# Two graph layers on one core: three-term products with their high terms first, and five instruction orders rewritten

## Chip, cores and metric

The kernel runs on one core of a Trainium2 chip. The metric is the device time of one execution in microseconds (us), as the median over runs. The engines are PE (TensorE), ACT (ScalarE), DVE (VectorE), POOL (GpSimd) and SP (SyncE, which here only issues transfers).

## The reference, cut to what matters

```python
# x: (128, 128, 512) float32, adj: (128, 128, 128) int32, all weights 512 x 512
def L0(x, adj):                                  # weight, wq, wk
    out, q, k = x @ weight, x @ wq, x @ wk
    alpha = einsum('bno,bmo->bnm', q, k)
    alpha = softmax(maximum(alpha, 0) * (adj != 0), axis=1)
    return einsum('bnm,bmo->bno', alpha, out)
def L1(x, adj):                                  # 16 heads of 32
    q, k, v = heads(x @ Wq + bq), heads(x @ Wk + bk), heads(x @ Wv + bv)
    s = einsum('bhqd,bhkd->bhqk', q, k) / sqrt(32)
    p = softmax(where(adj[:, None] == 0, -inf, s), axis=-1)
    return einsum('bhqk,bhkd->bhqd', p, v).reshape(b, s, 512) @ Wo + bo
x = layernorm(x + L0(x, adj))
x = layernorm(x + L1(x, adj))
```

## The kernel before

**Split numbers.** Every factor of a product is held as a sum of two float16 parts, a high part (HI) and the rest (LO). A product takes three matmuls into one PSUM bank: HI times HI, HI times LO and LO times HI. For each result that becomes a factor again, ACT reads the bank and writes the high part, and then DVE reads the bank and the high part and writes the low part (`lo_part`, L665). So a low part is always one ACT and one DVE instruction behind the matmuls.

**Tiles.** The 128 images go in 32 groups of 4 (GB). A group of the first layer is `t` (x times A, with A = wq wk^T made once; 4 jobs of 12 matmuls of 512 columns), `alpha` (2 jobs of 24 matmuls of 128 columns), the softmax (`p0`), `z` (4 jobs of 12 matmuls of 128 columns), `g` (the dense layer, one job of 12 matmuls of 512 columns for each image) and the first layer norm (`norm0`). `y_parts` splits its result, and `yT` turns it with a DMA transpose. The second layer is `q` and `k` (4 jobs each), `v` (one per image), `S` (the scores of one image, 48 small matmuls into four banks), `sm`, `exp`, `rc`, `nm` and `P` (16 softmax steps of a group, each of four heads), `pT` (a DMA transpose of each), `PV` (12 small matmuls each, four of them fill `pv_bank`), `o` (the result of an image, split into oT), `fin` (the output projection, 12 matmuls of 512 columns), `norm1` and its store.

**Order.** Nothing is scheduled at run time. Each engine has a list of steps (`PE_ORDER` and so on), which is one period of the pipeline; a step is (what, index, age), and `schedule` repeats the list once for each group, the age saying how many groups back the step belongs. Each engine takes its steps strictly in that order and waits on semaphores: `f_full` counts finished PE jobs, `f_hi` the high parts that ACT wrote, `f_free` the jobs whose bank DVE has read, `ohi_ready` and `o_ready` the two parts of `o`, `p0_ready` the images of `p0`.

**Banks.** Seven PSUM banks (RING) are handed out in turn to PE's jobs in their order; `S` takes four at once. A job waits until the one seven turns before it has been read by DVE (`ring_free`); for `S` that is the `sm` step of each bank. `pv_bank` is the eighth.

**Waits that the change touches.** `fin` waits for `o_ready`, the low part, before its first matmul; `alpha` and `g` wait for `f_free` of the last `t` and the last `z`; `z` waits until all four images of p0 are there. In each of them the three terms of a slice stand together (`split_product`, L413).

Of the kernel before, what the change touches and what calls it, by code (L numbers as in the profile page):

```python
# [12 lines left out]
P = 128  # L13
# [5 lines left out]
KT = 4  # L19
# [17 lines left out]
OT_BUFS = 2  # L37
# [12 lines left out]
]  # L50
ACT_ORDER = [
# [11 lines left out]
]  # L63
DVE_ORDER = [
# [13 lines left out]
]  # L78
POOL_ORDER = [
    ("nm", 15, 2), ("fin", 1, 2), ("residual1", 1, 1), ("nm", 0, 1), ("nm", 1, 1), ("nm", 2, 1), ("nm", 3, 1),  # L80
    ("fin", 2, 2), ("nm", 4, 1), ("residual1", 2, 1), ("nm", 5, 1), ("g", 0, 0), ("residual1", 3, 1), ("g", 1, 0),
    ("y_parts", 0, 0), ("g", 2, 0), ("y_parts", 1, 0), ("g", 3, 0), ("y_parts", 2, 0), ("y_parts", 3, 0),
    ("nm", 6, 1), ("nm", 7, 1), ("nm", 8, 1), ("fin", 3, 2), ("nm", 9, 1), ("nm", 10, 1), ("nm", 11, 1),
    ("nm", 12, 1), ("nm", 13, 1), ("nm", 14, 1), ("fin", 0, 1), ("residual1", 0, 0),
]
SP_ORDER = [
# [5 lines left out]
]  # L92

# [13 lines left out]
def taken(what, k, size):  # L107
    if what in IMAGE_STEPS:
        return k < size
    if what in PAIR_STEPS:  # L110
        return 2 * k < size
    if what in SOFTMAX_STEPS:
        return k < QUADS * size
    return True


def schedule(order, sizes):
    ages = [age for _, _, age in order]
    return [(what, k, p - age) for p in range(min(ages), len(sizes) + max(ages)) for what, k, age in order
            if 0 <= p - age < len(sizes) and taken(what, k, sizes[p - age])]  # L120
# [6 lines left out]
def graph_layers(nc, x, adj, w0, wq0, wk0, wq, bq, wk, bk, wv, bv, wo, bo, out):  # L127
# [4 lines left out]
        schedule(order, sizes) for order in (PE_ORDER, ACT_ORDER, DVE_ORDER, POOL_ORDER, SP_ORDER))  # L132
# [15 lines left out]
    def image(g, k):  # L148
        return first[g] + k
# [11 lines left out]
    with ExitStack() as ctx:  # L161
# [247 lines left out]
        def _(pe):  # L409
            def split_product(bank, left, right, k, of, last_inc=None):  # L410

                for n, (a, b) in enumerate([(HI, HI), (HI, LO), (LO, HI)]):
                    mm = pe.matmul(bank, left(a), right(b), start=(k == 0 and n == 0), stop=(k == of - 1 and n == 2))  # L413
                return mm

# [24 lines left out]
            def step(what, k, g):  # L440
# [25 lines left out]
                elif what == "alpha":  # L466
                    if k == 0:
                        pe.wait_ge(f_free, freed(g, "t", KT - 1))
                    bank = bank_for()
                    for n in range(2):  # L470
                        b = 2 * k + n
                        tok = slice(b * P, (b + 1) * P)
                        for t in range(KT):
                            mm = split_product(bank[:, n * P:(n + 1) * P], lambda p: xT[:, b, p, t, :], lambda p: bT[:, p, t, tok], t, KT)
# [3 lines left out]
                elif what == "z":  # L478
                    if k == 0:
                        pe.wait_ge(p0_ready, image(g, sizes[g]))  # L480
                        pe.wait_ge(xlo_ready, image(g, sizes[g]))
                    bank = bank_for()
                    for n in range(sizes[g]):
                        mm = split_product(bank[:, n * P:(n + 1) * P], lambda p: x_p[:, n, p, k * P:(k + 1) * P], lambda p: p0[:, p, n, :], 0, 1)
                    mm.then_inc(f_full, 1)
                elif what == "g":
                    if k == 0:
                        pe.wait_ge(f_free, freed(g, "z", KT - 1))
                        if g == 0:
# [51 lines left out]
                elif what == "fin":  # L541
                    pe.wait_ge(o_ready, image(g, k + 1))
                    if g == 0:
                        pe.wait_ge(w_split, WO_READY)
                    bank = bank_for()
                    for t in range(KT):
                        mm = split_product(bank[:, :], lambda p: oT[:, k % OT_BUFS, p, t, :], lambda p: W_O[:, p, t, :], t, KT)
                    mm.then_inc(f_full, 1)
# [345 lines left out]
```

## Time and profile before

| | |
|---|---|
| median of 3 runs | 2512.26 us (2509.77 to 2512.34) |
| the profiled execution | 2509.52 us, of which its span is 2507.7 us |
| PE matmuls | 2421.3 us busy (97%), 24648 instructions |
| DVE | 2093.6 us (83%) |
| ACT | 1959.3 us (78%) |
| POOL | 1267.1 us (51%) |
| granted TensorE clock | 0.995 of full speed |

The profile describes one execution. A busy share is that of the whole span, so it hides which wait ends last in one stretch; the profile's views of waits and of instructions in order of time show that.

### The profile page before, as it was taken

Reading aid. Unit: us, or ns where it says so; the run is one execution under the profiler, and the core shown is the slowest. Engines: PE = TensorE matmul, PEld = TensorE weight load, DVE = VectorE, ACT = ScalarE, POOL = GpSimd, SP = SyncE. Lnnn points to the kernel's source line nnn. Section 1 sums busy time; section 2 is a strip of 40 time slices with the busy share of each in tenths; the row PEclk is TensorE's granted clock in tenths of the full one; section 3 lists DMA queues with packets and bytes.
Section 4 is the critical chain, followed back from the end, with each engine's and each line's share of the span. In section 5 each row is a group of like instructions: output and inputs, shape, how many; then the busy total and the mean of one; then the engine's idle time right before and its main releaser. Section 6 shows DMA issues by size and latency. Waiting matters only on the chain.

```text
span 2507.7 us, 70006 instructions
## 1 busy us (share of the span) xinstructions
PE 2421.3 (97%) x24648; PEld 1247.3 (50%) x24648; DVE 2093.6 (83%) x7508; ACT 1959.3 (78%) x6286; POOL 1267.1 (51%) x1800
## 2 busy tenths in 40 slices
PE   8899999999999999999999999999999999999996
PEld 4444555544555545555445555445555445554452
DVE  5688888888888888888888888888888888888887
ACT  4578777878877888778787778788778787787877
POOL 0255554455554455554555544554544555545555
PEclk9999999999999999999999999999999999999998
DMA  6266655566665566555666556655556665665646
GB/s 175 63 115 119 129 113 110 116 125 119 119 121 100 113 132 123 107 119 112 117 124 125 113 111 113 127 119 121 115 107 112 134 119 106 120 113 116 130 89 119
DMA packets 888046, 293.22 MB, mean 117 GB/s; under 512 B 834832, under 2 KB 851216, under 8 KB 887696
## 3 DMA queue, kind: packets, MB, share of 16 engines
q1 hardware_dynamic: 887696, 288.75, 59.0%
q8 instruction: 196, 3.21, 0.6%
q14 instruction: 154, 1.26, 0.2%
HBM read 49.55 MB, written 33.55 MB: 33 GB/s over the span
## 4 chain that ended last, share of the span: by engine, by line
PE 64%; DVE 9%; POOL 9%; ACT 7%; issue 5%; DMA 5%; SPq 1%; ACTq 0%; POOLq 0%; DVEq 0%
PE ring L413 59%; ACT e L639 3%; POOL y_p L851 3%; PE pv_bank L538 3%; DVE sm L800 3%; DMA yT<-y_p 2%; DMA pT<-p_p 2%; PE ring L524 2%; POOL ln L845 2%; DVE ln L782 2%; DVE y_sb L779 2%; POOL yb L867 1%; ACT p_p L649 1%; ACT y_sb L611 1%; POOL ln L847 1%
## 5 line engine op out<-in xcount | busy, mean ns | idle before, releaser
L855 POOL TENSOR_TENSOR e<-e,einv 128x512 f32<-128x512 f32 x512 | 585.1, 1153 | 968.4 <-DVE einv L811 968.0
L639 ACT ACTIVATE e<-sm,nmax 128x128 f32<-128x128 f32 x2048 | 789.9, 388 | 7.8 <-DVE nmax L800 7.8
L800 DVE CUSTOM_DVE_ANT_0 sm<-ring,maskb 128x128 f32<-128x128 f32 x2048 | 460.7, 281 | 35.3 <-PE ring L524 35.2
L665 DVE SCALAR_TENSOR_TENSOR p_p<-e,p_p 128x512 f16<-128x512 f32 x512 | 445.8, 876 | 48.9 <-ACT p_p L649 44.8
L649 ACT ACTIVATE p_p<-e 128x512 f16<-128x512 f32 x512 | 314.2, 621 | 184.0 <-DMA pT<-p_p 141.3
L413 PE MATMUL ring<-W_O,oT 128*128 128x512 f16 x1536 | 357.0, 383 | 36.4 <-DVE oT L665 35.8
L639 ACT ACTIVATION_READ_ACCUMULATOR e<-sm,nmax 128x1 f32 x2048 | 386.1, 189 | 0.0
L413 PE MATMUL ring<-yT,W_Q 128*128 128x512 f16 x1536 | 347.4, 379 | 12.2 <-DMA yT<-y_p 10.9
L413 PE MATMUL ring<-W_V,yT 128*128 128x512 f16 x1536 | 348.9, 380 | 4.6 <-DMA yT<-y_p 4.6
L413 PE MATMUL ring<-xT,W_A 128*128 128x512 f16 x1536 | 347.5, 379 | 0.3 <-DMA xT<-x_p 0.3
L413 PE MATMUL ring<-W,bT 128*128 128x512 f16 x1536 | 342.0, 379 | 2.0 <-DVE bT L665 2.0
L413 PE MATMUL ring<-yT,W_K 128*128 128x512 f16 x1536 | 341.9, 379 | 0.0
L413 PEld LDWEIGHTS ring<-W_O,oT 128*128 128x128 f16 x1536 | 148.1, 98 | 218.3 <-DVE oT L665 42.1
L413 PEld LDWEIGHTS ring<-yT,W_Q 128*128 128x128 f16 x1536 | 145.7, 98 | 196.2 <-issue 25.7
L413 PEld LDWEIGHTS ring<-yT,W_K 128*128 128x128 f16 x1536 | 149.1, 98 | 184.0 <-issue 7.5
L413 PEld LDWEIGHTS ring<-W_V,yT 128*128 128x128 f16 x1536 | 149.1, 98 | 180.4 <-DMA yT<-y_p 5.5
L413 PEld LDWEIGHTS ring<-W,bT 128*128 128x128 f16 x1536 | 147.7, 98 | 179.2 <-DVE bT L665 2.4
L413 PEld LDWEIGHTS ring<-xT,W_A 128*128 128x128 f16 x1536 | 144.8, 98 | 174.6 <-DMA xT<-x_p 2.2
L611 ACT ACTIVATE y_sb<-y_sb,ln 128x512 f32<-128x512 f32 x128 | 104.1, 814 | 154.2 <-POOL ln L847 154.1
L788 DVE SCALAR_TENSOR_TENSOR qk<-ring,bqk,qk 128x512 f16<-128x512 f32 x256 | 181.5, 743 | 37.9 <-ACT qk L583 37.6
L867 POOL TENSOR_TENSOR yb<-y_sb,bo_all 128x512 f32<-128x512 f32 x128 | 178.4, 1394 | 52.4 <-DVE z_sb L820 52.4
L581 ACT ACTIVATE bT<-ring 128x512 f16<-128x512 f32 x256 | 151.3, 591 | 56.1 <-PE ring L413 46.7
(84 smaller groups left out, 3335.1 us busy)
## 6 DMA issues: line engine op xcount, KB each, us to landing
x_sb<-in_x SPq DMA_DIRECT2D x128, 256.0 KB, 2.7
out_x<-z_sb SPq DMA_DIRECT2D x128, 256.0 KB, 2.9
adj_i<-in_adj SPq DMA_DIRECT2D x32, 256.0 KB, 2.9
pT<-p_p SPq DMA_TRANSPOSE x512, 3.3
xT<-x_p SPq DMA_TRANSPOSE x128, 2.9
yT<-y_p SPq DMA_TRANSPOSE x128, 2.9
y_sb<-in_L_gnn_wq SPq DMA_DIRECT2D x1, 1024.0 KB, 5.5
yb<-in_L_gnn_wk SPq DMA_DIRECT2D x1, 1024.0 KB, 7.9
```

The source lines that it names most:

```text
L413: mm = pe.matmul(bank, left(a), right(b), start=(k == 0 and n == 0), stop=(k == of - 1 and n == 2))
L538: mm = pe.matmul(pv_bank[h * DH:(h + 1) * DH, quad * P:(quad + 1) * P], v_p[:, a, n, cols], pT[:, softmax(g, k) % PT_BUFS, b, h, :], start ...
L581: i = act.activation(dst, src, ACT.Copy, scale=scale)
L611: act.activation(y_sb[:, k, :], y_sb[:, k, :], ACT.Identity, bias=ln0[:, k, 10:11], scale=ln0[:, k, 9:10]).then_inc(y_ready, 1)
L639: act.activation(e1[:, softmax(g, k) % E_BUFS, h, :], sm[:, softmax(g, k) % SM_BUFS, h, :], ACT.Exp, scale=-1.0, bias=nmax[:, softmax(g, k ...
L649: act.activation(p_p[:, softmax(g, k) % P_BUFS, HI, :], e1[:, softmax(g, k) % E_BUFS, :, :].rearrange("p h m -> p (h m)"), ACT.Copy, scale ...
L665: return dve.scalar_tensor_tensor(out=dst, in0=src, scalar=scale, in1=hi, op0=ALU.mult, op1=ALU.subtract)
L788: dve.scalar_tensor_tensor(out=qk[:, n, LO, k, 0:toks], in0=front_bank(g, what, k)[:, 0:toks], scalar=bqk[:, n, k:k + 1], in1=qk[:, n, HI, ...
L800: last = dve.tensor_tensor_reduce(out=sm[:, softmax(g, k) % SM_BUFS, h, :], in0=s_bank(g, n, quad)[:, h * P:(h + 1) * P], in1=maskb[:, n, ...
L851: pool.tensor_tensor(y_p[:, k, LO, :], y_sb[:, k, :], y_p[:, k, HI, :], ALU.subtract).then_inc(ylo_ready, 1)
L855: pool.tensor_tensor(e1[:, n, :, :], e1[:, n, :, :], einv[:, n, :].unsqueeze(2).to_broadcast([P, 4, P]), ALU.mult).then_inc(e_normed, 1)
L867: pool.tensor_tensor(yb[:, k, :], y_sb[:, k, :], bo_all[:, :], ALU.add).then_inc(yb_ready, 1)
```

## The change

Three things are changed; the arithmetic, the number of matmuls of each kind, the tiles and the buffers stay.

1. `split_product` is taken apart for `alpha`, `g` and `fin`. First come the two terms of every slice that need no new low part (`high_terms`, 8 matmuls for four slices), then the four with it (`low_term`). The high terms wait for the high part alone (`f_hi`, or `ohi_ready`), the low terms for the low part (`f_free`, or `o_ready`); for `g` there is such a wait for each slice. `z` waits for p0 image by image.
2. All five order lists are new. Each holds the same steps; they stand in another order, and some are turned over the end of the list with an age changed by one.
3. `schedule` takes a second list that can order the last steps. All five are empty, so it changes nothing.

The lists, cut to the lines that the text speaks of (the rest is in the same manner):

```diff
 PE_ORDER = [
...
-    ("t", 3, 0), ("fin", 2, 2), ("alpha", 0, 0), ("alpha", 1, 0), ("v", 1, 1), ("v", 2, 1), ("z", 0, 0), ("z", 1, 0),
-    ("z", 2, 0), ("z", 3, 0), ("PV", 12, 2), ("PV", 13, 2), ("PV", 14, 2), ("PV", 15, 2), ("S", 2, 1), ("g", 0, 0),
-    ("g", 1, 0), ("fin", 3, 2), ("g", 2, 0), ("g", 3, 0), ("v", 3, 1), ("PV", 0, 1), ("PV", 1, 1), ("PV", 2, 1),
-    ("PV", 3, 1), ("S", 3, 1), ("fin", 0, 1), ("v", 0, 0), ("q", 0, 0), ("k", 0, 0), ("k", 1, 0), ("k", 2, 0),
-    ("PV", 4, 1), ("PV", 5, 1), ("PV", 6, 1), ("PV", 7, 1), ("q", 1, 0), ("k", 3, 0), ("q", 2, 0), ("q", 3, 0),
...
+    ("t", 3, 0), ("S", 1, 1), ("fin", 2, 2), ("alpha", 0, 0), ("alpha", 1, 0), ("v", 1, 1), ("v", 2, 1), ("z", 0, 0),
+    ("z", 1, 0), ("z", 2, 0), ("z", 3, 0), ("PV", 12, 2), ("PV", 13, 2), ("PV", 14, 2), ("PV", 15, 2), ("S", 2, 1),
+    ("g", 0, 0), ("fin", 3, 2), ("g", 1, 0), ("g", 2, 0), ("g", 3, 0), ("v", 3, 1), ("PV", 0, 1), ("PV", 1, 1),
+    ("PV", 2, 1), ("PV", 3, 1), ("S", 3, 1), ("fin", 0, 1), ("v", 0, 0), ("q", 0, 0), ("q", 1, 0), ("k", 0, 0),
+    ("PV", 4, 1), ("PV", 5, 1), ("PV", 6, 1), ("PV", 7, 1), ("k", 1, 0), ("q", 2, 0), ("k", 2, 0), ("k", 3, 0),
...
 ACT_ORDER = [
...
-    ("y_parts", 0, 0), ("P", 5, 1), ("norm0", 1, 0), ("y_parts", 1, 0), ("norm0", 2, 0), ("y_parts", 2, 0),
-    ("o", 0, 1), ("norm0", 3, 0), ("y_parts", 3, 0), ("v", 3, 1), ("exp", 8, 1), ("x_parts", 0, -1),
...
+    ("exp", 11, 2), ("P", 9, 2), ("v", 0, 1), ("x_parts", 1, 0), ("q", 0, 1), ("exp", 12, 2), ("k", 0, 1),
+    ("o", 1, 2), ("P", 10, 2), ("x_parts", 2, 0), ("q", 1, 1), ("x_parts", 3, 0), ("P", 11, 2), ("exp", 13, 2),
...
+    ("exp", 5, 1), ("exp", 6, 1), ("exp", 7, 1), ("norm0", 0, 0), ("y_parts", 0, 0), ("norm1", 2, 2), ("P", 4, 1),
+    ("norm0", 1, 0), ("P", 5, 1), ("y_parts", 1, 0), ("norm0", 2, 0), ("y_parts", 2, 0), ("v", 3, 1), ("o", 0, 1),
+    ("norm0", 3, 0), ("y_parts", 3, 0), ("exp", 8, 1), ("x_parts", 0, -1), ("P", 6, 1), ("exp", 9, 1), ("P", 7, 1),
+    ("exp", 10, 1), ("P", 8, 1), ("norm1", 3, 2),
...
 DVE_ORDER = [
...
-    ("P", 3, 1), ("sm", 8, 1), ("rc", 5, 1), ("sm", 9, 1), ("g", 0, 0), ("g", 1, 0), ("sm", 10, 1), ("fin", 3, 2),
-    ("g", 2, 0), ("P", 4, 1), ("rc", 6, 1), ("rc", 7, 1), ("sm", 11, 1), ("g", 3, 0), ("o", 0, 1), ("P", 5, 1),
-    ("fin", 0, 1), ("P", 9, 1), ("rc", 11, 1), ("x_parts", 1, -1), ("k", 0, 0), ("P", 10, 1), ("q", 0, 0),
...
+    ("sm", 8, 1), ("rc", 5, 1), ("g", 0, 0), ("rc", 6, 1), ("fin", 3, 2), ("sm", 9, 1), ("g", 1, 0), ("sm", 10, 1),
+    ("g", 2, 0), ("g", 3, 0), ("P", 4, 1), ("sm", 11, 1), ("rc", 7, 1), ("P", 5, 1), ("v", 3, 1), ("o", 0, 1),
+    ("rc", 8, 1), ("P", 6, 1), ("sm", 12, 1), ("rc", 9, 1), ("x_parts", 0, -1), ("sm", 13, 1), ("P", 7, 1),
+    ("rc", 10, 1), ("P", 8, 1), ("mask_size", 0, 0), ("sm", 14, 1), ("sm", 15, 1), ("v", 0, 0), ("mask", 0, 0),
+    ("q", 0, 0), ("P", 9, 1), ("rc", 11, 1), ("q", 1, 0), ("fin", 0, 1), ("x_parts", 1, -1), ("k", 0, 0),
...
 POOL_ORDER = [
...
-    ("fin", 2, 2), ("nm", 4, 1), ("residual1", 2, 1), ("nm", 5, 1), ("g", 0, 0), ("residual1", 3, 1), ("g", 1, 0),
-    ("y_parts", 0, 0), ("g", 2, 0), ("y_parts", 1, 0), ("g", 3, 0), ("y_parts", 2, 0), ("y_parts", 3, 0),
...
+    ("nm", 2, 1), ("residual1", 2, 1), ("nm", 3, 1), ("fin", 2, 2), ("nm", 4, 1), ("nm", 5, 1), ("residual1", 3, 1),
+    ("g", 0, 0), ("g", 1, 0), ("y_parts", 0, 0), ("g", 2, 0), ("y_parts", 1, 0), ("g", 3, 0), ("y_parts", 2, 0),
+    ("y_parts", 3, 0), ("nm", 6, 1), ("fin", 3, 2), ("nm", 7, 1), ("nm", 8, 1), ("nm", 9, 1), ("nm", 10, 1),
...
 SP_ORDER = [
-    ("pT", 12, 1), ("adj", 0, -2), ("pT", 13, 1), ("norm1", 0, 1), ("adjT", 0, -1), ("pT", 14, 1), ("pT", 15, 1),
-    ("pT", 0, 0), ("norm1", 1, 1), ("pT", 1, 0), ("pT", 2, 0), ("load", 0, -2), ("load", 1, -2), ("load", 2, -2),
-    ("pT", 3, 0), ("load", 3, -2), ("yT", 0, -1), ("yT", 1, -1), ("yT", 2, -1), ("yT", 3, -1), ("pT", 4, 0),
...
+    ("load", 0, -2), ("pT", 2, 0), ("pT", 3, 0), ("load", 1, -2), ("norm1", 2, 1), ("yT", 0, -1), ("yT", 1, -1),
+    ("yT", 2, -1), ("yT", 3, -1), ("pT", 4, 0), ("load", 2, -2), ("pT", 5, 0), ("pT", 6, 0), ("pT", 7, 0),
...
+    ("pT", 10, 0), ("xT", 3, -2), ("pT", 11, 0), ("pT", 12, 0), ("norm1", 0, 0), ("adj", 0, -3),
...
```

The code of PE:

```diff
@@ -407,11 +419,24 @@
 
         @block.tensor
         def _(pe):
-            def split_product(bank, left, right, k, of, last_inc=None):
-
-                for n, (a, b) in enumerate([(HI, HI), (HI, LO), (LO, HI)]):
+            BOTH_READY, NEW_LEFT, NEW_RIGHT = (
+                ((HI, HI), (HI, LO), (LO, HI)), ((HI, HI), (HI, LO), (LO, HI)), ((HI, HI), (LO, HI), (HI, LO)))
+
+            def split_product(bank, left, right, k, of):
+
+                for n, (a, b) in enumerate(BOTH_READY):
                     mm = pe.matmul(bank, left(a), right(b), start=(k == 0 and n == 0), stop=(k == of - 1 and n == 2))
                 return mm
+
+            def high_terms(bank, left, right, k, of, terms):
+
+                for n, (a, b) in enumerate(terms[:2]):
+                    pe.matmul(bank, left(a), right(b), start=(k == 0 and n == 0), stop=False)
+
+            def low_term(bank, left, right, k, of, terms):
+
+                a, b = terms[2]
+                return pe.matmul(bank, left(a), right(b), start=False, stop=(k == of - 1))
 
 
             pe.wait_ge(consts_ready, 1)
@@ -465,32 +490,49 @@
                     mm.then_inc(f_full, 1)
                 elif what == "alpha":
                     if k == 0:
-                        pe.wait_ge(f_free, freed(g, "t", KT - 1))
+                        pe.wait_ge(f_hi, his_done(g, "t", KT - 1))
                     bank = bank_for()
-                    for n in range(2):
+
+                    def scores(part, n):
                         b = 2 * k + n
                         tok = slice(b * P, (b + 1) * P)
                         for t in range(KT):
-                            mm = split_product(bank[:, n * P:(n + 1) * P], lambda p: xT[:, b, p, t, :], lambda p: bT[:, p, t, tok], t, KT)
+                            mm = part(bank[:, n * P:(n + 1) * P], lambda p: xT[:, b, p, t, :], lambda p: bT[:, p, t, tok], t, KT, NEW_RIGHT)
+                        return mm
+
+                    for n in range(2):
+                        scores(high_terms, n)
+                        if k == 0 and n == 0:
+                            pe.wait_ge(f_free, freed(g, "t", KT - 1))
+                        mm = scores(low_term, n)
                     mm.then_inc(f_full, 1)
                     if g == 0 and 2 * k + 2 == sizes[0]:
                         bias_product()
                 elif what == "z":
+                    bank = bank_for()
                     if k == 0:
-                        pe.wait_ge(p0_ready, image(g, sizes[g]))
                         pe.wait_ge(xlo_ready, image(g, sizes[g]))
-                    bank = bank_for()
                     for n in range(sizes[g]):
+                        if k == 0:
+                            pe.wait_ge(p0_ready, image(g, n + 1))
                         mm = split_product(bank[:, n * P:(n + 1) * P], lambda p: x_p[:, n, p, k * P:(k + 1) * P], lambda p: p0[:, p, n, :], 0, 1)
                     mm.then_inc(f_full, 1)
                 elif what == "g":
-                    if k == 0:
-                        pe.wait_ge(f_free, freed(g, "z", KT - 1))
-                        if g == 0:
-                            pe.wait_ge(w_split, W0_READY)
+                    if k == 0 and g == 0:
+                        pe.wait_ge(w_split, W0_READY)
                     bank = bank_for()
+
+                    def dense(part, t):
+                        return part(bank[:, :], lambda p: bT[:, p, t, k * P:(k + 1) * P], lambda p: W_0[:, p, t, :], t, KT, NEW_LEFT)
+
                     for t in range(KT):
-                        mm = split_product(bank[:, :], lambda p: bT[:, p, t, k * P:(k + 1) * P], lambda p: W_0[:, p, t, :], t, KT)
+                        if k == 0:
+                            pe.wait_ge(f_hi, his_done(g, "z", t))
+                        dense(high_terms, t)
+                    for t in range(KT):
+                        if k == 0:
+                            pe.wait_ge(f_free, freed(g, "z", t))
+                        mm = dense(low_term, t)
                     mm.then_inc(f_full, 1)
                 elif what in ("q", "k"):
                     if k == 0:
@@ -539,12 +581,19 @@
                                            pT[:, softmax(g, k) % PT_BUFS, b, h, :], start=(m == 0), stop=(m == 2))
                     mm.then_inc(pv_done, 1)
                 elif what == "fin":
-                    pe.wait_ge(o_ready, image(g, k + 1))
+                    pe.wait_ge(ohi_ready, image(g, k + 1))
                     if g == 0:
                         pe.wait_ge(w_split, WO_READY)
                     bank = bank_for()
+
+                    def dense(part, t):
+                        return part(bank[:, :], lambda p: oT[:, k % OT_BUFS, p, t, :], lambda p: W_O[:, p, t, :], t, KT, NEW_LEFT)
+
                     for t in range(KT):
-                        mm = split_product(bank[:, :], lambda p: oT[:, k % OT_BUFS, p, t, :], lambda p: W_O[:, p, t, :], t, KT)
+                        dense(high_terms, t)
+                    pe.wait_ge(o_ready, image(g, k + 1))
+                    for t in range(KT):
+                        mm = dense(low_term, t)
                     mm.then_inc(f_full, 1)
 
             run_steps(pe_steps, step)
```

## Rows read from the trace of the kernel before

**Rows 1.** The page, part 1: busy time, share and instructions of each engine.

```profile
PE 2421.3 (97%) x24648; PEld 1247.3 (50%) x24648; DVE 2093.6 (83%) x7508; ACT 1959.3 (78%) x6286; POOL 1267.1 (51%) x1800
```

**Rows 2.** Waits of PE over the span: total us, times, longest us.

```profile
PE ring L413 <- DVE oT L665: 35.8, 36, 3.0
```

**Rows 3.** The same, from 210.5 to 2337 us.

```profile
PE ring L413 <- DVE oT L665: 24.1, 28, 1.1
PE ring L413 <- DMA yT<-y_p: 10.3, 19, 1.6
PE ring L413 <- DVE p L665: 2.2, 3, 1.0
```

**Rows 4.** PE in order of time: start, us, what, idle before and releaser.

```profile
210.50 2.76 PE L413 MATMUL ring<-W_O,oT 128*128 128x512 f16 x12 [0.88 <-DVE oT L665]
...
1198.86 2.76 PE L413 MATMUL ring<-W_O,oT 128*128 128x512 f16 x12 [0.88 <-DVE oT L665]
1201.46 2.75 PE L413 MATMUL ring<-W_V,yT 128*128 128x512 f16 x12
1204.53 2.75 PE L413 MATMUL ring<-yT,W_Q 128*128 128x512 f16 x12 [0.32 <-DMA yT<-y_p]
...
1269.62 2.75 PE L413 MATMUL ring<-W_V,yT 128*128 128x512 f16 x12
1272.30 0.85 PE L538 MATMUL pv_bank<-pT,v_p 128*32 128x128 f16 x48
...
2265.09 2.76 PE L413 MATMUL ring<-W_O,oT 128*128 128x512 f16 x12 [0.88 <-DVE oT L665]
```

**Rows 5.** All engines in order of time, 1272.2 to 1275.2 us.

```profile
1272.92 0.63 ACT L622 ACTIVATE y_p<-y_sb 128x512 f16<-128x512 f32 x1
1273.45 0.58 ACT L656 ACTIVATE oT<-pv_bank 128x512 f16<-128x512 f32 x1
1274.07 0.69 DVE L665 SCALAR_TENSOR_TENSOR oT<-pv_bank,oT 128x512 f16<-128x512 f32 x1 [2.11 <-ACT oT L656]
1274.67 1.58 DVE L665 SCALAR_TENSOR_TENSOR p_p<-e,p_p 128x512 f16<-128x512 f32 x1
```

**Rows 6.** POOL in order of time, the chain between `g` and yT.

```profile
1200.23 1.16 POOL L851 TENSOR_TENSOR y_p<-y_sb,y_p 128x512 f16<-128x512 f32 x1 [0.48 <-ACT y_p L622]
...
1266.46 1.27 POOL L867 TENSOR_TENSOR yb<-y_sb,bo_all 128x512 f32<-128x512 f32 x1 [1.71 <-DVE z_sb L820]
1267.82 0.19 POOL L842 TENSOR_SCALAR ln<-ln 128x1 f32<-128x1 f32 x1
...
1274.55 1.16 POOL L851 TENSOR_TENSOR y_p<-y_sb,y_p 128x512 f16<-128x512 f32 x1
```

**Rows 7.** DVE in order of time: `P` 4 and the `g` step of image 3.

```profile
1268.78 0.66 DVE L665 SCALAR_TENSOR_TENSOR p_p<-e,p_p 128x512 f16<-128x512 f32 x1
...
1270.33 0.69 DVE L779 SCALAR_TENSOR_TENSOR y_sb<-ring,x_sb 128x512 f32<-128x512 f32 x1
...
1271.77 0.18 DVE L784 BATCH_NORM_AGGREGATE ln<-ln 128x2 f32<-128x6 f32 x1
```

**Rows 8.** The page, part 5: the softmax steps of ACT and DVE.

```profile
L639 ACT ACTIVATE e<-sm,nmax 128x128 f32<-128x128 f32 x2048 | 789.9, 388 | 7.8 <-DVE nmax L800 7.8
L800 DVE CUSTOM_DVE_ANT_0 sm<-ring,maskb 128x128 f32<-128x128 f32 x2048 | 460.7, 281 | 35.3 <-PE ring L524 35.2
L649 ACT ACTIVATE p_p<-e 128x512 f16<-128x512 f32 x512 | 314.2, 621 | 184.0 <-DMA pT<-p_p 141.3
```

**Rows 9.** PE in order of time: head and tail.

```profile
40.20 4.48 PE L413 MATMUL ring<-bT,xT 128*128 128x128 f16 x48 [3.25 <-DVE bT L665]
52.64 10.53 PE L413 MATMUL ring<-W,bT 128*128 128x512 f16 x48 [1.42 <-DVE bT L665]
106.66 2.85 PE L413 MATMUL ring<-bT,xT 128*128 128x128 f16 x48 [1.42 <-DVE bT L665]
...
2482.54 5.30 PE L413 MATMUL ring<-W_O,oT 128*128 128x512 f16 x12 [3.01 <-DVE oT L665]
```

More of the change, by code:

```diff
@@ L42 @@
 PE_ORDER = [
[7 rows of a table removed]
[7 rows of a table added]
 ]
 ACT_ORDER = [
[11 rows of a table removed]
[7 rows of a table added]
+    ("exp", 5, 1), ("exp", 6, 1), ("exp", 7, 1), ("norm0", 0, 0), ("y_parts", 0, 0), ("norm1", 2, 2), ("P", 4, 1),
+    ("norm0", 1, 0), ("P", 5, 1), ("y_parts", 1, 0), ("norm0", 2, 0), ("y_parts", 2, 0), ("v", 3, 1), ("o", 0, 1),
+    ("norm0", 3, 0), ("y_parts", 3, 0), ("exp", 8, 1), ("x_parts", 0, -1), ("P", 6, 1), ("exp", 9, 1), ("P", 7, 1),
+    ("exp", 10, 1), ("P", 8, 1), ("norm1", 3, 2),
 ]
 DVE_ORDER = [
[13 rows of a table removed]
[13 rows of a table added]
 ]
 POOL_ORDER = [
-    ("nm", 15, 2), ("fin", 1, 2), ("residual1", 1, 1), ("nm", 0, 1), ("nm", 1, 1), ("nm", 2, 1), ("nm", 3, 1),
-    ("fin", 2, 2), ("nm", 4, 1), ("residual1", 2, 1), ("nm", 5, 1), ("g", 0, 0), ("residual1", 3, 1), ("g", 1, 0),
-    ("y_parts", 0, 0), ("g", 2, 0), ("y_parts", 1, 0), ("g", 3, 0), ("y_parts", 2, 0), ("y_parts", 3, 0),
-    ("nm", 6, 1), ("nm", 7, 1), ("nm", 8, 1), ("fin", 3, 2), ("nm", 9, 1), ("nm", 10, 1), ("nm", 11, 1),
-    ("nm", 12, 1), ("nm", 13, 1), ("nm", 14, 1), ("fin", 0, 1), ("residual1", 0, 0),
[5 rows of a table added]
 ]
 SP_ORDER = [
[5 rows of a table removed]
-]
[5 rows of a table added]
+]
+PE_TAIL = ""
+ACT_TAIL = ""
+DVE_TAIL = ""
+POOL_TAIL = ""
+SP_TAIL = ""
 FRONT_JOBS = ("t", "alpha", "z", "g", "q", "k", "v", "fin")
@@ L114, in taken, with schedule @@
     return True
-def schedule(order, sizes):
+def schedule(order, tail, sizes):
     ages = [age for _, _, age in order]
-    return [(what, k, p - age) for p in range(min(ages), len(sizes) + max(ages)) for what, k, age in order
-            if 0 <= p - age < len(sizes) and taken(what, k, sizes[p - age])]
+    last = []
+    for row in tail.split():
+        what, k, back = row.split(".")
+        last.append((what, int(k), len(sizes) - 1 - int(back)))
+    ending = set(last)
+    steady = [(what, k, p - age) for p in range(min(ages), len(sizes) + max(ages)) for what, k, age in order
+                if 0 <= p - age < len(sizes) and taken(what, k, sizes[p - age])]
+    return [step for step in steady if step not in ending] + last
 def numbered(steps, jobs):
@@ L131, in graph_layers @@
     pe_steps, act_steps, dve_steps, pool_steps, sp_steps = (
-        schedule(order, sizes) for order in (PE_ORDER, ACT_ORDER, DVE_ORDER, POOL_ORDER, SP_ORDER))
+        schedule(order, tail, sizes) for order, tail in (
+            (PE_ORDER, PE_TAIL), (ACT_ORDER, ACT_TAIL), (DVE_ORDER, DVE_TAIL), (POOL_ORDER, POOL_TAIL), (SP_ORDER, SP_TAIL)))
     job_at = numbered(pe_steps, FRONT_JOBS)
```

42 rows, old and new, of tables (ACT_ORDER, DVE_ORDER, PE_ORDER, POOL_ORDER) are left out of this document.

## The prediction

> **What bounds the kernel now.** I read the busy shares first [rows 1]. PE's matmuls cover 97% of the span, DVE is next with 83%. A busy share of PE can mislead, since matmuls overlap, so I looked at their pace: `fin` of image 0 starts at 1198.86 us and the job behind it at 1201.46 [rows 4]. That is 2.60 us for 12 matmuls of 512 columns, 0.217 us each, and nearly all jobs of that form keep it. PE is therefore bound by its own stream, and what can be won without taking matmuls away is its waits. The same `fin` in two far periods, 210.50 and 2265.09, gives the period: 2054.59 / 27 = 76.10 us [rows 4].
>
> Then the waits. Of 35.8 us that PE spends on the low part of `o`, 24.1 us are in 28 waits between 210.5 and 2337 us, one in each period [rows 2, 3]; every one stands in front of `fin` 0, 0.88 us as a rule [rows 4]. The next is the turned `y` ahead of `q` 0, 10.3 us in 19 times [rows 3], then the low part of p0 with 2.2 us. All the rest of a period runs at pace. Head and tail have waits of their own [rows 9].
>
> Last, the stretch around `fin` 0, all engines together [rows 5]. PE finishes `PV` 3 near 1273.15. ACT is then still in `y_parts` 2, and starts on `o` at 1273.45, about 0.25 us late. DVE starts on the low part at 1274.07, which takes 0.69, and `fin` follows at 1274.8. PE had only `S` 3 to do meanwhile, 0.79 us (`PV` and `S` together are 1272.30 to 1273.93).
>
> **The change, part by part.** The sum is made against the profiled execution's own 2509.5 us, of which 2507.7 is the span; the median of the three runs is 2.7 us more.
>
> *`fin` on the high part.* The high part of `o` is written 0.58 to 0.62 us after 1273.45, so at 1274.07 [rows 5]. PE was free at 1274.81 - 0.88 = 1273.93. The wait shrinks from 0.88 to about 0.17 us, a gain of 0.71. The low part is wanted 8 matmuls later, 8 x 0.217 = 1.73 us; it is there 0.74 us after the high part, so DVE may be 1.0 us late before its wait shows. In the new lists `v` 3 stands ahead of `o` 0 on ACT and DVE. PE finished `v` 3 before `PV` 0 to 3 began, so ACT can do its half microsecond in the 0.79 us of `PV`; it costs nothing unless `y_parts` 2 is as late as before, and then 0.3 to 0.5 us. 28 periods x 0.71 = 19.9 us.
>
> *The wait for yT.* This is what is late next. If `fin` 0 starts 0.71 us earlier, `q` 0 wants the last yT 0.71 earlier too, and it already waits 0.32 in this period [rows 4]. Its chain doesn't pass through that wait: `g` 3, layer norm, `y_parts` 3, yT. On POOL, the chain is full from 1267.82 to the end of the last `y_parts` at 1201.39 (a period on, 1277.3), except 0.48 us ahead of that one [rows 6]. It begins late because `residual1` 3 stands in front of `g` 1 and waits until 1266.46 for DVE's read of `yb` in `fin` 3. The new POOL list moves `residual1` 3 away. But it also moves `g` 1 behind `fin` 3 on PE, whose end is then 1264.44 instead of 1261.85 (two or three jobs of 2.59 ahead of `v` 3 at 1269.62 [rows 4]). DVE needs 0.2 + 1.6 us for it (a `g` step is 1270.33 to 1271.95 [rows 7]), so POOL can begin near 1266.3, 1.5 us earlier than 1267.82. ACT gives about 0.6 of it back, since `v` 3 and `o` 0 now precede `norm0` 3. I take 0.9 us of lead against 0.71 to 0.88 wanted, so the wait for yT stays near its 10.3 us. Bounds: the wait gone (-10 us), or the whole 19.9 us given back.
>
> *`g` and `z`.* `z` waits image by image, which takes most of the 2.2 us [rows 3]: -2. The split of `g` wins nothing in the steady periods, where no wait stands before it; it pays for `P` 2 moved ahead of `z` 3 on DVE, which is hidden behind 16 high terms, if `P` takes its 0.66 [rows 7].
>
> *`alpha`.* No wait in steady periods either. In the head it can hide 8 matmuls of 128 columns, 0.45 us. In the second group `S` 1 (0.79 us) now also stands between `t` 3 and `alpha`, so 1.24 of 1.42 us go. The first `g` loses its 1.42 [rows 9]. Head: -0.45 - 1.24 - 1.42 = -3.1.
>
> *The other `fin` waits.* 36 - 28 = 8 waits with 35.8 - 24.1 = 11.7 us lie in the first periods and the tail [rows 2, 3], the longest 3.01 [rows 9]. Each can lose the DVE instruction, 0.69; in the tail ACT's exp steps are in the way of some. Between 0 and 5.5, I take -3.
>
> *The added waits of PE*, some 15 in each group, are for things that are mostly long done. Between jobs that have one or two satisfied waits today the pace is 2.60 as inside a job [rows 4], so I take nothing; at 0.1 us each they would cost 28 x 1.5 = 42 us, the upper bound, for which I see no row.
>
> *New waits from the order.* Two places have no slack. First, `S` 3 needs four banks, the last freed by `sm` 11, which now stands behind `g` 3 and `P` 4 on DVE. From the start of `v` 3 to that of `S` 3 PE has 2.68 + 0.79 = 3.47 us; DVE needs 0.2 + 1.6 + 0.6 + 0.85 (four of 0.281, overlapped [rows 8]) = 3.25. Second, `k` 2 takes the bank that `fin` 0 held, and DVE reads that only after the low part of `q` 1. ACT reaches `q` 1 behind five exp steps (4 x 0.388 = 1.55 each), five `P` (0.52 from start to start) and eight more, 15.3 us after `y_parts` 3, and may lose 1.2 waiting for `nm` 7, as POOL now does `fin` 3 first [rows 8]. That makes 1216.0 (in the time of the period shown); PE begins `k` 2 at 1203.5 (1204.53 less the gain) + 13.8 (five jobs of 2.6 and four `PV`) = 1217.3, which wants `q` 1 by 1216.0. I take 0.15 us a period for both, +4, with 0 and 1 us as bounds. The SP list's moves (`load` 2 and 3 behind yT, the store of `norm1` 0 ahead of `pT` 13) I cost at nothing: `load` 3 arrives some 3 us after `pT` 8, ACT needs it only after `q` 1, and the xT made from it is wanted 4 us after it can land. `pT` 13 still stands behind the adj load, which waits for DVE's `adj01`, now about 2.5 us later; that holds ACT's `P` 1, not `alpha`, because `P` 2 has moved away.
>
> Sum: -19.9 - 2 - 3.1 - 3 + 4 = -24, so 2485.5 for an execution like the profiled one and 2487 as a median.
>
> One row speaks against the order: DVE's `P` at 1274.67 takes 1.58 us, where that at 1268.78 takes 0.66; POOL's `y_parts` runs beside the first, at 1274.55 [rows 5 to 7]. The Trainium skill, SBUF — State Buffer, section on who interferes with whom, says that a DVE instruction with two SBUF inputs and a GpSimd instruction that reads SBUF exclude each other for the whole instruction. The trace agrees with that rule. By the rule the new `P` 4, which follows `g` 3 while POOL is in its chain, could take 1.58 in each period, and the sum would be about -4 (rival 3).
>
> **The rivals.**
> 1. *Everything goes* (0.13). The lead of the yT chain is large enough and no new wait comes: -24 - 4 - 10 = -38, 2471. For it: POOL's 1.5 us. Against: ACT's queue behind `o` 0.
> 2. *yT takes the place* (0.17). The last yT lands when it did, PE waits at `q` 0 what it saved at `fin` 0. Only head, tail and p0 are left, -8: 2501.5. For it: 0.32 us of wait already there. Against: `residual1` moved.
> 3. *No net change* (0.08). `P` 4 at 1.58 makes `sm` 11 0.9 late, `S` 3 waits 0.7, and the 0.71 at `fin` is gone: -24 + 20 = -4, 2505 to 2510. Against: it needs a `y_parts` on POOL at just that moment.
> 4. *Slower* (0.12). ACT is late at `q` 1, so DVE is late at `fin` 0 and `k` 2 waits for its bank. With 0.86 us won in a period (24 / 28), it decides from 1.0 us of lateness on; at 1.5 us it is 28 x 1.4 - 24 = +15, 2525. For it: slack of nothing. Against: ACT has 141.3 us of waits for pT in which it can catch up [rows 8], and it is busy 78%.
>
> **How the numbers follow.** My forecast, 2477 to 2499, has 0.50; the rivals 0.13, 0.17, 0.08 and 0.12. Within 0.2% (5 us, about what a measurement of this kernel tells from nothing) is 2507 to 2517: rival 3 and a little of 2, 0.10. Slower 0.12, faster 0.78. The range from 2471 (rival 1) to 2510 (rivals 2 and 3) leaves out rival 4 and what lies under 2471.
>
> **What would show it.** PE's wait on the low part of `o` falls from 24.1 to under 6 us; a wait on ACT's high part of about 0.2 us appears ahead of `fin` 0; the period is 75.2 to 75.5 instead of 76.1. The wait for yT stays near 10 us (rival 1: gone; rival 2: 25 to 30). A wait on `sm` ahead of `S` 3 means rival 3, one on `z_sb` ahead of `k` 2 rival 4. I am wrong if added waits cost PE time by themselves: then jobs of `g` and `fin` are longer than 2.60 with no releaser shown.

## The result: no gain, slower by 0.19%

The changed kernel takes 2514.79 us (median of 22 runs, 2510.71 to 2519.38), the kernel before 2510.93 us (22 runs, 2507.46 to 2512.89). The ratio is 1.0019 with an interval of 1.0013 to 1.0025. I had forecast 2487 us, faster by 1%, and a range that ended at 2510.

The page of the changed kernel, part 1, answers to [rows 1].

```profile
PE 2428.3 (97%) x24648; PEld 1247.3 (50%) x24648; DVE 2074.3 (83%) x7508; ACT 1942.8 (77%) x6286; POOL 1267.5 (50%) x1800
```

PE does the same 24648 matmuls and is busy 7.0 us longer. Its waits from 210 to 2337 us answer to [rows 3].

```profile
PE ring L428 <- DMA yT<-y_p: 23.6, 35, 2.7
PE ring L428 <- DVE p L714: 9.3, 19, 0.7
PE ring L566 <- DVE qk L837: 5.5, 13, 1.1
PE ring L428 <- DMA xT<-x_p: 1.5, 3, 0.7
PE ring L566 <- DVE nmax L849: 0.2, 1, 0.2
```

The wait on the low part of `o` is gone, 24.1 us of it. The waits together are 40.1 us, where they were 40.2 us before (the three of [rows 3] and 3.6 us of smaller ones): yT has 23.6 instead of 10.3, the low part of p0 9.3 instead of 2.2, and there is a new one of 5.5 ahead of `S` 0, for the low parts of `q` and `k`. Here is PE around one `fin` 0; it answers to [rows 4].

```profile
1197.44 0.85 PE L580 MATMUL pv_bank<-pT,v_p 128*32 128x128 f16 x48
1198.41 0.85 PE L566 MATMUL ring<-qk 32*128 32x128 f16 x48
1199.19 1.90 PE L434 MATMUL ring<-W_O,oT 128*128 128x512 f16 x8
1200.93 1.03 PE L439 MATMUL ring<-W_O,oT 128*128 128x512 f16 x4
1202.07 2.76 PE L428 MATMUL ring<-W_V,yT 128*128 128x512 f16 x12
1205.79 0.38 PE L428 MATMUL ring<-yT,W_Q 128*128 128x512 f16 x1 [0.96 <-DMA yT<-y_p]
```

The reader is to see two things. `fin` (8 and 4 matmuls) follows `S` with no wait and goes through without one, and `q` 0 then waits 0.96 us. And some lost time carries no mark: from the start of `fin` to that of `v` 0 there are 2.88 us where 12 matmuls take 2.60, and from `PV` to `S` 0.97 where it is 0.79 elsewhere. In the profile the modelled end of a job lies past the start of the next (a job of 12 has 2.75 us and the next starts after 2.60), so a gap under some 0.2 us counts as busy. Starts, not waits, give the balance. `v` 3 of the first group starts at 129.16 us before and 127.55 after, that of the last but one at 2411.56 and 2417.04:

| span | head, to the first | 30 periods | tail |
|---|---|---|---|
| before | 129.16 | 2282.40 | 96.1 |
| changed | 127.55 | 2289.49 | 94.7 |
| difference | -1.6 | +7.1 | -1.4 |

These are the rows of the changed kernel for it.

```profile
127.55 2.75 PE L428 MATMUL ring<-W_V,yT 128*128 128x512 f16 x12
...
2417.04 2.75 PE L428 MATMUL ring<-W_V,yT 128*128 128x512 f16 x12
```

So the steady periods lost 7.1 us, where I had them win 18. The listed waits did not grow, so these 7.1 us are unmarked time. From start to start, over the 28 periods between 210 and 2337 us, it lies mainly in two places: `z` 0 is 13.1 us over its pace (8.5 of them marked as the wait for p0), where it was 0.1 before, and `fin` 0 to `v` 0 is 5.8 us over (2.1 marked), where it was 0.4.

### The profile page after: what moved, and what is told of

Same layout as the page of the kernel before. It is cut to its first block, busy times and chain, and to the rows that moved or that the text cites. A ratio compares the mean times of both kernels' runs of the same rounds, so it can differ in the third digit from the quotient of the medians.

```text
span 2511.7 us, 70006 instructions
## 1 busy us (share of the span) xinstructions
PE 2428.3 (97%) x24648; PEld 1247.3 (50%) x24648; DVE 2074.3 (83%) x7508; ACT 1942.8 (77%) x6286; POOL 1267.5 (50%) x1800
## 4 chain that ended last, share of the span: by engine, by line
PE 47%; DVE 18%; ACT 17%; DMA 8%; issue 5%; POOL 4%; SPq 1%; ACTq 0%; POOLq 0%; DVEq 0%
PE ring L428 24%; PE ring L434 12%; ACT e L688 7%; PE ring L439 6%; DMA pT<-p_p 5%; DVE p_p L714 4%; ACT qk L632 3%; PE pv_bank L580 3%; DVE sm L849 2%; DMA yT<-y_p 2%; DVE qk L837 2%; POOL y_p L900 2%; PE ring L566 2%; ACT p_p L698 2%; DVE x_p L714 1%
## 5 line engine op out<-in xcount | busy, mean ns | idle before, releaser
L904 POOL TENSOR_TENSOR e<-e,einv 128x512 f32<-128x512 f32 x512 | 606.2, 1191 | 815.3 <-DVE einv L860 814.9
L428 PE MATMUL ring<-yT,W_K 128*128 128x512 f16 x1536 | 347.4, 379 | 0.0
L428 PE MATMUL ring<-xT,W_A 128*128 128x512 f16 x1536 | 342.2, 379 | 1.5 <-DMA xT<-x_p 1.5
L434 PE MATMUL ring<-W_O,oT 128*128 128x512 f16 x1024 | 245.7, 383 | 5.2 <-ACT oT L705 4.5
L434 PE MATMUL ring<-W,bT 128*128 128x512 f16 x1024 | 242.2, 379 | 0.0
L630 ACT ACTIVATE bT<-ring 128x512 f16<-128x512 f32 x256 | 145.0, 596 | 66.4 <-PE ring L428 65.9
L632 ACT ACTIVATE qk<-ring,bqk 128x512 f16<-128x512 f32 x256 | 166.0, 672 | 24.4 <-PE ring L428 24.3
L714 DVE SCALAR_TENSOR_TENSOR bT<-ring,bT 128x512 f16<-128x512 f32 x256 | 171.5, 680 | 6.8 <-ACT bT L630 5.9
```

The lines of the kernel that those rows point to most:

```text
L630: i = act.activation(dst, src, ACT.Copy, scale=scale)
L632: i = act.activation(dst, src, ACT.Identity, bias=bias, scale=scale)
L714: return dve.scalar_tensor_tensor(out=dst, in0=src, scalar=scale, in1=hi, op0=ALU.mult, op1=ALU.subtract)
L904: pool.tensor_tensor(e1[:, n, :, :], e1[:, n, :, :], einv[:, n, :].unsqueeze(2).to_broadcast([P, 4, P]), ALU.mult).then_inc(e_normed, 1)
```

## The experiments

Twelve kernels ran in three sets, each set with its own runs of the kernel before; ratios are to these. Three theories: A, the turned `y` takes the place of the low part of `o`; B, the order lists cost what the code wins; C, the added waits cost PE time by themselves. "Waits" are PE's from 210 to 2337 us. Counts of periods and medians are of 29 groups, from the third to the last but one; the end of `v` 3 is taken 0.22 us after the start of its last matmul, some 0.1 us before `PV` begins.

**First set: the two halves, and two causes of a late yT.**

`code_old_orders`: the five lists of before under the changed code. 

> The changed code of PE (high terms first, its own waits) with the five order lists of before. Theory A, the turned y takes the place of the low part of o: PE's wait on the low part of o goes from 24.1 to under 3 us between 210 and 2337 us, its wait for yT goes up from 10.3 to 25 to 33, and the time is only 2 to 10 us below before, a ratio of 0.996 to 0.999. Theory B, the order lists cost what the code wins: the yT wait stays near 10 us and the ratio is 0.990 to 0.993. Theory C, the added waits cost PE time by themselves: jobs of g and alpha are longer from start to start, ratio 1.00 or more.

Measured: 0.9973 (0.9963 to 0.9984), 2504.01 against 2510.57 us. Its waits:

```profile
PE ring L429 <- DMA yT<-y_p: 26.6, 30, 2.1
PE ring L435 <- ACT oT L706: 4.1, 24, 0.4
PE pv_bank L581 <- DMA pT<-p_p: 1.4, 4, 0.6
PE ring L429 <- DMA xT<-x_p: 0.9, 3, 0.4
```

This is theory A alone: 24.1 us at `fin` became 4.1, and 10.3 at `q` 0 became 26.6. By its starts of `v` 3 (126.09 and 2406.80) the head won 3.1 us, the 30 periods 1.7. B's 10 us of yT wait is out. So is C, by the ratio and by the pace: `g` 0, now with eight waits inside it, is 0.3 us over its pace of 2.59 in all 28 periods together, as it was before, and `alpha` 0 is 0.0 over in both.

`new_orders_old_code`: the opposite half. 

> The order lists of the changed kernel with the code of before. Theory A: the wait ahead of fin 0 is there again (24 us or more), that for yT falls back to about 10 us, since the two share one stretch of slack; new waits ahead of g (z's low part) and ahead of S come to 10 to 20 us; ratio 1.005 to 1.010. Theory B: the ratio is 1.008 to 1.012, the whole of it by waits that the lists bring. Theory C: ratio 0.995 to 1.003, as the waits that cost are gone.

Measured: 1.0210 (1.0196 to 1.0224), 2565.28 us, twice what theories A and B had.

```profile
PE ring L418 <- DVE oT L670: 24.2, 28, 1.0
PE ring L418 <- DVE bT L670: 21.8, 27, 0.8
PE ring L418 <- DVE p L670: 21.7, 23, 2.1
PE ring L418 <- DMA yT<-y_p: 7.5, 12, 1.7
```

The lists without the code wait 0.8 us in nearly each period for the low part of `z` (bT) and in 23 of them on p0, each 22 us in all. The changed code hides the first wholly, the second by more than half (9.3 us are left). So both A and B hold in part: the lists cost 0.46% on the changed code (1.0019 against 0.9973).

`residual_after_g0`: one step put back.

```diff
-    ..., ("nm", 5, 1), ("residual1", 3, 1), ("g", 0, 0), ("g", 1, 0),
+    ..., ("nm", 5, 1), ("g", 0, 0), ("residual1", 3, 1), ("g", 1, 0),
```

> The changed kernel with one step of POOL's list put back behind g 0: residual1 3, which now stands ahead of it and waits for fin 3. POOL can then do g 0 about 2 us earlier and reaches the last y_parts earlier. If POOL's chain is what makes yT late: the yT wait falls from 23.6 to 10 us or less, ratio 0.994 to 0.998 against before. If the SP queue is what makes it late (all four yT wait for v 3 and go out one after another, 1.3 us each): the last y_parts is earlier but yT lands when it did, the yT wait stays at 18 to 24 us, ratio 1.000 to 1.002.

Measured: 1.0019 (1.0010 to 1.0028), yT wait 26.1 us. The numbers are those of the second reading, but the run doesn't decide between the two, as the edit did not do what it was made for: the last `y_parts` ends 4.23 us after the end of `v` 3 (median), and 4.31 in the changed kernel. It only shows that the place of `residual1` 3 hardly moves POOL's chain under the new lists. The next run decides.

`yT_by_image`: SP's wait taken apart.

```diff
-    elif k == 0:
-        for reader, last in (("q", KT - 1), ("k", KT - 1), ("v", sizes[g - 1] - 1)):
-            sp.wait_ge(f_full, jobs_done(g - 1, reader, last))
+    else:
+        if k == 0:
+            for reader in ("q", "k"):
+                sp.wait_ge(f_full, jobs_done(g - 1, reader, KT - 1))
+        sp.wait_ge(f_full, jobs_done(g - 1, "v", k))
```

> The changed kernel with the wait of the four yT transposes taken apart: yT k waits for v k of the group before (the only v job that reads that slot), no longer all of them for v 3. If the SP queue is what makes yT late: the first three go out before v 3 ends, the yT wait falls from 23.6 to 5 to 12 us, ratio 0.994 to 0.998 against before. If POOL's chain is: the wait stays at 18 to 24 us and the ratio at 1.000 to 1.002.

Measured: 0.9985 (0.9976 to 0.9993).

```profile
PE ring L568 <- DVE qk L839: 15.8, 25, 1.1
PE ring L430 <- DMA yT<-y_p: 8.1, 28, 0.4
PE ring L430 <- DVE p L716: 7.8, 18, 0.7
```

The last `y_parts` ends at 4.32 us after `v` 3, as before the edit, and the wait for yT falls by 15.5 us. So what the edit took away, the queue of transposes behind `v` 3, made two thirds of that wait under the new lists. There is one yT buffer, and its first transpose waited for the last reader. These rows of the changed kernel show a period in which the queue ended last:

```profile
818.78 0.85 PE L580 MATMUL pv_bank<-pT,v_p 128*32 128x128 f16 x48
818.94 6.47 SPq L405 DMA_TRANSPOSE yT<-y_p  x4
...
821.72 2.33 SPq L405 DMA_TRANSPOSE yT<-y_p  x1
821.84 1.15 POOL L900 TENSOR_TENSOR y_p<-y_sb,y_p 128x512 f16<-128x512 f32 x1 [0.47 <-ACT y_p L671]
824.10 1.32 SPq L405 DMA_TRANSPOSE yT<-y_p  x1
827.21 2.97 PE L428 MATMUL ring<-yT,W_Q 128*128 128x512 f16 x13 [1.48 <-DMA yT<-y_p]
```

The lines with x1 are the third and the fourth of the four transposes. The last `y_parts` ends at 821.84 + 1.15 = 822.99, its transpose is the fourth and starts at 824.10, 1.11 us later, because the third took 2.33 us to issue. By the usual 1.3 us for an issue and 2.9 to land, the fourth would start 0.2 + 3.9 = 4.1 us after `v` 3, which is 0.2 before POOL is ready, and yT would be there at 7.0, where PE has 0.79 + 0.79 + 2.6 + 2.6 = 6.8 us of work. It is the longer issues that put the queue last: one of the four took over 1.5 us (up to 2.48) in 23 of the 29 periods, and the fourth started 0.15 us or more after its `y_parts` in 20. In the other nine it followed at once, and POOL's chain and this one transpose set yT, as at 1275.29, where the burst of four ends with POOL's last `y_parts` and one issue:

```profile
1275.12 0.85 PE L580 MATMUL pv_bank<-pT,v_p 128*32 128x128 f16 x48
1275.29 5.30 SPq L405 DMA_TRANSPOSE yT<-y_p  x4
1278.18 1.16 POOL L900 TENSOR_TENSOR y_p<-y_sb,y_p 128x512 f16<-128x512 f32 x1 [0.47 <-ACT y_p L671]
```

With the edit the fourth follows its `y_parts` at once in 28 of the 29, and what is left, 8.1 us, is POOL's chain. But freeing yT brought only 0.34% on the changed kernel: the waits ahead of `S` 0 grew by 10.3 us, to 15.8.

**Second set: the same causes under the old lists, and p0 under the new.**

`old_orders_yT_by_image`: the changed code, the old lists, the SP edit. 

> The changed code with the order lists of before, and yT k waits for v k alone. The run with the old lists had 26.6 us of yT wait. If the SP queue behind v 3 makes it (four transposes in a row, 1.3 us each and 2.9 to land, against 6.8 us of PE work): the wait falls to 5 to 12 us and the ratio to before is 0.989 to 0.993. If POOL's chain to the last y_parts makes it under these lists: the first three transposes go out earlier but the last does not; wait 18 to 26 us, ratio 0.995 to 0.998.

Measured: 0.9971 (0.9960 to 0.9981), yT wait 26.3 us. Nothing (0.9973 without it): here POOL's chain comes last. The last `y_parts` ends 5.14 us after `v` 3, and its transpose follows at once in 19 of 29 periods without the edit and in 28 with it.

`old_orders_residual_later`: as `code_old_orders`, with POOL's step moved the other way.

```diff
-    ..., ("g", 0, 0), ("residual1", 3, 1), ("g", 1, 0), ("y_parts", 0, 0), ...
+    ..., ("g", 0, 0), ("g", 1, 0), ("residual1", 3, 1), ("y_parts", 0, 0), ...
```

> The changed code with the old lists, and only POOL's residual1 3 moved from ahead of g 1 to behind it, so that it no longer holds up g 1 while it waits for fin 3. POOL's chain: the last y_parts comes 1 to 1.5 us earlier, wait for yT 5 to 12 us, ratio 0.989 to 0.993. SP queue: the last y_parts is earlier, yT lands at most 0.6 us earlier, wait 14 to 26 us, ratio 0.994 to 0.998.

Measured: 0.9934 (0.9921 to 0.9948), 2491.38 us. The ratio lies between those of the two readings, and the wait (23.1 us) is that of the second: the last `y_parts` is 0.95 us earlier (4.19 after `v` 3), its transpose only 0.44, as it now has to wait 0.15 us or more for the queue in 20 of 29 periods. The edit also took ACT's `y_parts` 2 out of the way of `o`, so the 4.1 us ahead of `fin` went (ACT starts on `o` 1.00 us after `v` 3 instead of 1.25), and unmarked gaps with it: PE is busy 2421.4 us here and 2426.0 in `code_old_orders`.

`old_orders_both`: both edits. 

> Both edits on the changed code with the old lists. If yT has two bounds one close behind the other (SP's queue behind v 3, and POOL's chain), only both together free it: wait under 3 us, ratio 0.988 to 0.991. If PE is then held by ACT and DVE instead (as with the new lists, where waits ahead of S came in the place of the yT wait): ratio 0.993 to 0.996 with 10 us or more of waits on DVE.

Measured: 0.9910 (0.9896 to 0.9923), 2485.0 against 2507.83 us. It beats both kernels. By its starts of `v` 3 (126.34 and 2389.47) the 30 periods are 19.3 us shorter than before. The wait is 19.4 us, not under 3, and it is still for yT:

```profile
PE ring L431 <- DMA yT<-y_p: 19.4, 34, 1.7
```

SP and POOL of this run show why. The last `y_parts` ends at 1187.49 + 1.15 = 1188.64, its transpose is the fourth of the burst and starts at 1188.88, and `q` 0 starts at 1191.99 instead of 1191.47. So both still bound it: the queue holds the fourth transpose up by 0.24 us here, and by 0.15 or more in 16 of the 29 periods, while POOL's chain alone is about as long as PE's work. The queue still bites because the burst starts late, at 1183.79, behind a load (`load` 3 stands ahead of yT in the old list of SP) that is issued at 1183.29. The SP list of the changed kernel under the other old lists, which would take that load out of the way, was not tried.

```profile
1183.29 0.33 SPq L388 DMA_DIRECT2D x_sb<-in_x  x1
1183.79 3.33 SPq L408 DMA_TRANSPOSE yT<-y_p  x2
...
1187.49 1.15 POOL L903 TENSOR_TENSOR y_p<-y_sb,y_p 128x512 f16<-128x512 f32 x1 [0.71 <-ACT y_p L674]
1188.88 1.23 SPq L408 DMA_TRANSPOSE yT<-y_p  x1
...
1191.99 2.75 PE L431 MATMUL ring<-yT,W_Q 128*128 128x512 f16 x12 [0.52 <-DMA yT<-y_p]
```

`new_orders_yT_rc3_later`: `yT_by_image`, and DVE's `rc` 3 behind the low parts of p0.

```diff
-    ("p0", 0, 0), ("rc", 3, 1), ("p0", 1, 0),
+    ("p0", 0, 0), ("p0", 1, 0), ("rc", 3, 1),
```

> The changed kernel with yT by image, and DVE's rc 3 moved behind the low parts of p0. rc 3 releases POOL's nm 3, and while that reads, the low parts of p0 took 1.40 us for two instead of 0.61. If that is what makes p0 late: its wait falls from 7.8 us to under 2 us, and the ratio to before is 0.994 to 0.997 (0.9985 without the edit). If p0 is late because the alpha chain starts late: the wait stays at 6 us or more and the ratio at 0.998.

Measured: 0.9969 (0.9958 to 0.9981); the wait for p0 is 0.9 us. So that wait came from `rc` 3; the intervals of the two ratios overlap (0.9976 to 0.9993 without the edit), so what it is worth in time is less sure. `rc` 3 releases POOL's `nm` 3. In `yT_by_image` that runs beside the low parts of images 2 and 3, and they take 1.40 us; in this run all four take 1.23.

```profile
1248.80 0.62 DVE L716 SCALAR_TENSOR_TENSOR p<-e,st,p 128x128 f16<-128x128 f32 x2
...
1249.42 1.40 DVE L716 SCALAR_TENSOR_TENSOR p<-e,st,p 128x128 f16<-128x128 f32 x2
...
1249.59 1.08 POOL L906 TENSOR_TENSOR e<-e,einv 128x512 f32<-128x512 f32 x1 [4.14 <-DVE einv L862]
```

```profile
1246.30 1.23 DVE L716 SCALAR_TENSOR_TENSOR p<-e,st,p 128x128 f16<-128x128 f32 x4
```

**Third set: what high terms first is worth, and the rest.**

`old_code_residual_later`: the kernel before with POOL's step later, nothing else. 

> The kernel before with residual1 3 behind g 1, nothing else. y_parts 2 no longer holds ACT when PV 3 ends, so o starts 0.25 us earlier: the wait ahead of fin 0 is 0.6 to 0.7 us instead of 0.88 (17 to 20 us in all), and the yT wait falls from 10.3 to under 6 us. Ratio 0.994 to 0.997. Rival (POOL's step is only in the way once the wait at fin is gone): ratio 0.998 to 1.000.

Measured: 0.9963 (0.9950 to 0.9976), with 18.8 us of waits on the low part of `o` (as expected) and 12.1 on yT (more than expected). The edit pays in the old kernel too.

`old_code_both_edits`: both edits on the kernel before. 

> The kernel before, all its code of PE and its lists, with residual1 3 behind g 1 and yT by image. Changed code with the same edits came to 0.991. Theory A (the low part of o is worth its time once the turned y is no longer behind it): the wait for the low part of o stays at 16 to 24 us, that for yT falls below 5 us, ratio 0.994 to 0.997. Rival (the two edits alone give the gain and high terms first is worth nothing): ratio 0.990 to 0.992.

Measured: 0.9941 (0.9929 to 0.9953). Its waits:

```profile
PE ring L415 <- DVE oT L667: 18.7, 29, 0.7
PE ring L415 <- DMA yT<-y_p: 5.8, 11, 1.0
```

Set beside `old_orders_both`, high terms first took 18.7 us of wait away, 13.6 of it came back at yT once more (5.8 became 19.4), and it won 0.3%: 2.2 us in the head and 6.1 in the 30 periods, by the starts of `v` 3 (128.55 and 2397.80 here).

`old_orders_both_fin_only`: as `old_orders_both`, with `alpha`, `z` and `g` in the code of before. 

> As the run with both edits on the changed code with the old lists (0.991), but alpha, z and g have the code of before; only fin is split. Under the old lists no steady period has a wait there. Theory A: only head waits come back, 2 to 3 us, ratio 0.991 to 0.993. Theory C (added waits cost PE time by themselves): 11 of 15 added waits are gone from each group, so it is faster, ratio 0.985 to 0.989.

Measured: 0.9923 (0.9911 to 0.9935). No gain from 11 fewer waits in a group (the 30 periods are 1.4 us longer than in `old_orders_both`), so theory C falls; the first `v` 3 is 2.65 us later (128.99), the head part of A.

`new_orders_three_edits`: the changed kernel with yT by image, `rc` 3 later and `residual1` 3 behind `g` 0. 

> The changed kernel with its own lists, yT by image, rc 3 behind the low parts of p0, and residual1 3 behind g 0. The first two came to 0.9969. If POOL's residual1 holds yT once the queue behind v 3 is gone: 0.993 to 0.996. If PE is then held ahead of S by the low parts of q and k (13.7 us of waits): the time does not change, 0.996 to 0.998.

Measured: 0.9945 (0.9931 to 0.9960), runs from 2489.71 to 2502.06. The interval touches that of the run without the third edit (0.9969, 0.9958 to 0.9981), and the profiled execution is the slowest of its six; there the wait ahead of `S` is 14.0 us, as before. Whether the third edit does anything here stays open.

## Why the prediction was wrong, by its steps

- *`fin` on the high part*: right. Under the old lists the wait is 0.17 us (4.1 in 24), as worked out; under the new it is gone.
- *The wait for yT*: this step failed. I wrote that it stays near its 10.3 us, as POOL's chain would lead by 0.9 us. It came to 23.6 us, and 26.6 under the old lists. The lead itself was right: the last `y_parts` ends 4.31 us after `v` 3, 5.14 before, 0.83 earlier. What I missed is the second chain that ends beside it, the four transposes behind `v` 3. Their fourth start moved by only 0.55 us (5.17 to 4.62 after `v` 3, medians), and `yT_by_image` shows what that costs: with the queue out of the way the wait is 8.1 us, near what I forecast for POOL's chain alone. Part of my lead was luck, too. I misread the new list of POOL: `residual1` 3 isn't moved away but ahead of `g` 0, where it waits for `fin` 3 all the same. It does little harm there because `fin` 3 has moved ahead of `g` 1 on PE: POOL starts on it 8.97 us before the end of `v` 3, where it was 5.75 us in the kernel before (medians). Rival 2 was the nearest mechanism. Under the old lists it holds (yT lands 7.97 us after `v` 3, 8.03 before) and gave 0.9973, that is 2504 us where it had 2501.5; in the changed kernel the costs of the new lists come on top.
- *New waits from the order*: mis-sized, +4 us in the sum. The lists as a whole cost 0.46% on the changed code, 11.5 us. The two places that I had named weren't the costly ones: `S` 3 lost under 0.2 us, and `k` 2 shows no wait. Those that I had costed at nothing or less were: p0 (9.3 us, where I had taken 2 off), `S` 0 behind the low parts of `q` and `k` (5.5), xT (1.5).
- *DVE beside POOL*: the row was read rightly, for the wrong place. `P` 4 at 1274.19 takes 0.84 us, not 1.58, but the low parts of p0 run beside `nm` 3 in many periods; 31 of the 128 take over 500 ns in the changed kernel, 2 before, and with `rc` 3 moved the longest is 354. The Trainium skill, SBUF — State Buffer, section "Who interferes with whom", says that a DVE instruction with two SBUF inputs contends with a GpSimd instruction that reads SBUF. These rows agree with it.
- *Hidden `P` 2 ahead of `z` 3*: right for the changed code. `new_orders_old_code` shows its price without the high terms, 21.8 us.
- *Head*: 3.1 us forecast, 3.1 measured under the old lists, 1.6 under the new, where the first `q` 0 waits 4.36 us for yT. In the other runs with the changed code and the new lists the first `v` 3 starts between 126.12 and 128.74 us (127.55 in this one), so the head's share is unsure by a microsecond or more. *Tail*, and the other `fin` waits: 3 us forecast, 1.4 measured in the tail.
- *Added waits at nothing*: right (`old_orders_both_fin_only`, and the pace of `g` 0).

## What to carry to other kernels

When a wait is taken from an engine, look for every chain that ends within that wait's length behind it; each buffer with one slot has its own chain, from its last reader through the queue that refills it. Work out the slack of each against the work that is left, not against the time that passes now. When code and order change together, run the halves apart: here they were 0.9973 and 1.0210, and the whole 1.0019.

## What the hardware showed that I had not expected

A transpose on SP is not always 1.3 us. In the changed kernel one of the yT transposes takes 1.23 to 2.48 us to issue, and with that the four in a row 5.30 to 6.5 us; the landing comes 2.7 to 5.2 us (median 3.1) after the start of the issue. The long ones belong to the burst: where the four go out apart, in `yT_by_image`, 4 of the 116 in 29 periods are over 1.5 us, and 23 in the changed kernel. What in the burst makes them long stays open. The longest wait of the changed kernel, 2.7 us, is such a transpose. It starts when its `y_parts` has ended, takes 2.21 us to issue, and lands 5.2 us after its start.

```profile
744.55 1.15 POOL L900 TENSOR_TENSOR y_p<-y_sb,y_p 128x512 f16<-128x512 f32 x1 [0.47 <-ACT y_p L671]
745.73 2.21 SPq L405 DMA_TRANSPOSE yT<-y_p  x1
751.15 4.04 PE L428 MATMUL ring<-yT,W_Q 128*128 128x512 f16 x18 [2.71 <-DMA yT<-y_p]
```

So a chain that is 0.2 us short by the usual times is short by more in most periods. And 7 us of PE's lost time were counted as busy.
